# Cross-attention with a neighbour graph: exps over two score banks at once, PV woven into the scores

## The diff under test

The two pairs of PSUM banks (`psA`, `psB`) and (`psS[0]`, `psS[1]`) become one two-bank tensor each. A pair of banks holds two groups of scores, and one exp reads 800 columns over both. There are two pairs in rotation in place of three single banks, so the scores of pair q wait for the exp of pair q - 2, and pair 1 uses `psB` too, which adds a wait on `pts_ready`. TensorE issues score pairs 0, 1 and 2, then PV of group 0, then score pair 3, then PV of groups 1 to 7 in ascending order (before: the even groups, then the odd). ScalarE copies the mask column when the exps of the tile before are through, no longer when its PV is. The memset of `psK[0]` moves ahead of the neighbour search, right behind that of `psK[1]`, with a wait of its own.

```diff
--- before.py
+++ after.py
@@ -162,15 +162,18 @@
 
         def bank(name):
             return es.enter_context(nc.psum_tensor(name, [P, D], F32))
-        psA, psB = bank("psA"), bank("psB")
-        psS = [bank("psS0"), bank("psS1")]
+        psAB = es.enter_context(nc.psum_tensor("psAB", [P, 2, D], F32))
+        psSS = es.enter_context(nc.psum_tensor("psSS", [P, 2, D], F32))
+        psA, psB = psAB[:, 0, :], psAB[:, 1, :]
+        psS = [psSS[:, 0, :], psSS[:, 1, :]]
         psK = [bank("psK0"), bank("psK1")]
         psG = [bank("psG0"), bank("psG1")]
         q_bank = psG[0]
         strip_banks = [psK[0], psS[1]]
         adj_banks = [psB, psS[0]]
         a_banks = [*psS, psA, psG[1]]
-        s_banks = [*psS, psA]
+        s_pairs = [psSS, psAB]
+        NP = NG // 2
         turned_banks = [psS[0], psA]
         w_banks = [psA, psB, psS[0], psK[1], *psG]
 
@@ -621,7 +624,7 @@
                     if not first:
 
                         sc.wait_ge(v_cur_ready, before)
-                        sc.wait_ge(s_done, before * NG)
+                        sc.wait_ge(s_done, before * NP)
                     sc.wait_ge(v_done, before + s)
                     for part in range(2):
                         sc.wait_ge(act_turned, (before + s) * 2 + part + 1)
@@ -662,12 +665,12 @@
                 sc.activation(sq_half[:], psA[:], ACT.Copy).then_inc(sq_ready, 1)
                 with sc.Fori(0, n) as s:
 
-                    sc.wait_ge(pv_done[1], before + s)
+                    sc.wait_ge(p_ready, (before + s) * NP)
                     sc.activation(mask_cur[:], mask_col[:, bass.ds(s * B + b, 1)], ACT.Copy).then_inc(mask_cur_ready, 1)
                     sc.wait_ge(mask_cur_ready, before + s + 1)
-                    for g in range(NG):
-                        sc.wait_ge(s_done, (before + s) * NG + g + 1)
-                        sc.activation(probs[:, g * GH:g * GH + GH, :].rearrange("p h l -> p (h l)"), s_banks[g % len(s_banks)][:, 0:GH * L], ACT.Exp,
+                    for q in range(NP):
+                        sc.wait_ge(s_done, (before + s) * NP + q + 1)
+                        sc.activation(probs[:, q * 2 * GH:(q + 1) * 2 * GH, :].rearrange("p (e h) l -> p e (h l)", e=2), s_pairs[q % 2][:, :, 0:GH * L], ACT.Exp,
                                       bias=mask_cur[:], scale=SCALE / QK_UP ** 2).then_inc(p_ready, 1)
                 if not first:
                     sc.wait_ge(turned_done, b * 2)
@@ -913,7 +916,7 @@
                     if not first:
                         graph_add(b - 1, k)
 
-            def neighbours(b, first, last):
+            def neighbours(b, first, last, in_first):
 
 
                 tiles = None
@@ -924,6 +927,11 @@
                 v.tensor_scalar(neg_maxT[0:NH, :], psK[1][0:NH, 0:L], -1.0, None, ALU.mult).then_inc(neg_max_ready, 1)
                 v.wait_ge(neg_max_ready, b + 1)
                 v.memset(psK[1][:, 0:KC * L], 0.0).then_inc(pv_cleared, 1)
+                if first:
+                    v.wait_ge(v_ready, in_first)
+                else:
+                    v.wait_ge(strip_ready, b * KC + KC - 1)
+                v.memset(psK[0][:, 0:KC * L], 0.0).then_inc(pv_cleared, 1)
                 def result():
 
                     for e in range(2):
@@ -954,8 +962,6 @@
                             tiles = tiles_of(v, b + 1)
                         result_rests()
                     near_difference(b, at)
-                    if at == 0:
-                        v.memset(psK[0][:, 0:KC * L], 0.0).then_inc(pv_cleared, 1)
                     near_marks(b, at)
                 v.wait_ge(o_done, b + 1)
                 v.wait_ge(xr_ready, b + 1)
@@ -987,15 +993,16 @@
 
 
             def body(b, first, last):
-                tiles = neighbours(b - 1, first, False)
+                tiles = neighbours(b - 1, first, False, n0)
                 tile_maxima(b, tiles, False, last)
 
-            tile_maxima(0, tiles_of(v, 0), True, False)
+            n0, before0 = tiles_of(v, 0)
+            tile_maxima(0, (n0, before0), True, False)
             body(1, True, False)
             with v.Fori(2, B - 1) as b:
                 body(b, False, False)
             body(B - 1, False, True)
-            neighbours(B - 1, False, True)
+            neighbours(B - 1, False, True, n0)
 
             def sloped(h):
                 cols = slice(h * HP, (h + 1) * HP)
@@ -1289,30 +1296,44 @@
                     pe.wait_ge(neg_max_ready, b + 1)
                     pe.wait_ge(q_diag_lo_ready, (b + 1) * KC)
                     pe.wait_ge(q_diag_hi_ready, (b + 1) * KC)
-                    for g in range(NG):
-
-                        scores = s_banks[g % len(s_banks)]
-                        pe.wait_ge(p_ready, at * NG + max(g + 1 - len(s_banks), 0))
-                        if scores is psA:
+
+                    def scores(q):
+
+                        pair = s_pairs[q % 2]
+                        pe.wait_ge(p_ready, at * NP + max(q - 1, 0))
+                        if q == 1:
                             pe.wait_ge(sq_ready, b + 1)
-                        for part in range(2):
-                            nc.tensor.matmul(scores[:, 0:GH * L], k_two[:, bass.ds(s, 1), g // 2, g % 2, :].rearrange("p s n -> p (s n)"),
-                                             q_diag[part][:, g].rearrange("p h l -> p (h l)"), start=part == 0, stop=False)
-                        for j in range(GH):
-                            h = g * GH + j
-                            last = nc.tensor.matmul(scores[:, j * L:j * L + L], ident_bf[:, h:h + 1].to_broadcast([P, P]),
-                                                    neg_maxT[:], start=False, stop=j == GH - 1)
+                            if not first:
+                                pe.wait_ge(pts_ready, b * BLOCKS)
+                        for e in range(2):
+                            g = 2 * q + e
+                            for part in range(2):
+                                nc.tensor.matmul(pair[:, e, 0:GH * L], k_two[:, bass.ds(s, 1), q, e, :].rearrange("p s n -> p (s n)"),
+                                                 q_diag[part][:, g].rearrange("p h l -> p (h l)"), start=part == 0, stop=False)
+                            for j in range(GH):
+                                h = g * GH + j
+                                last = nc.tensor.matmul(pair[:, e, j * L:j * L + L], ident_bf[:, h:h + 1].to_broadcast([P, P]),
+                                                        neg_maxT[:], start=False, stop=j == GH - 1)
                         last.then_inc(s_done, 1)
-                    pe.wait_ge(v_cur_ready, at + 1)
-                    pe.wait_ge(pv_cleared, (b + 1) * 2)
-
-                    for g in [*range(0, NG, 2), *range(1, NG, 2)]:
-                        pe.wait_ge(p_ready, at * NG + g + 1)
+
+                    def weigh(g):
+
+                        if g == 0:
+                            pe.wait_ge(v_cur_ready, at + 1)
+                            pe.wait_ge(pv_cleared, (b + 1) * 2)
+                        pe.wait_ge(p_ready, at * NP + g // 2 + 1)
                         for j in range(GH):
                             last = nc.tensor.matmul(psK[g % 2][VC * j:VC * j + VC, (g // 2) * L:(g // 2) * L + L], v_cur[:, g * GH + j, :],
                                                     probs[:, g * GH + j, :], start=False, stop=False, skip_group_check=True)
                         if g >= NG - 2:
                             last.then_inc(pv_done[g % 2], 1)
+
+                    for q in range(3):
+                        scores(q)
+                    weigh(0)
+                    scores(3)
+                    for g in range(1, NG):
+                        weigh(g)
 
                 if not last_batch:
                     if not first:
```

## The program it belongs to

```python
Q = (hidden_states @ Wq.T + bq).reshape(B, L, NH, HD)
K = (vision_features @ Wk.T + bk).reshape(B, Vn, NH, HD)
Vv = (vision_features @ Wv.T + bv).reshape(B, Vn, NH, HD)
scores = jnp.einsum('blhd,bvhd->bhlv', Q, K) / np.sqrt(HD)
scores = jnp.where(mask, scores, -jnp.inf)
attn = jax.nn.softmax(scores, axis=-1)
ctx = jnp.einsum('bhlv,bvhd->blhd', attn, Vv).reshape(B, L, H)
x = layernorm(hidden_states + ctx @ Wo.T + bo) * ln_g + ln_b
...
idx = _knn_indices(xyz, 8)          # xyz is the context, points is x
for i in range(4):
    p = _lrelu(points)
    c = jnp.einsum('oi,bin->bon', w_center[i], p)
    gn = jnp.einsum('oi,bikn->bokn', w_neighbor[i], _group_point(p, idx_t))
    points = (c + gn.sum(axis=2)) / 9.0 + points
```

## The kernel as it stood

| | |
|---|---|
| time, median of 3 runs | 571.24 us (570.27 to 571.38) |
| the profiled execution, time and span | 569.54 us, 567.8 us |
| TensorE matmul (PE) busy | 515.0 us, 91% |
| VectorE (DVE) busy | 406.5 us, 72% |
| ScalarE (ACT) busy | 231.2 us, 41% |
| GpSimd (POOL) busy | 214.2 us, 38% |
| exps: 96 of 400 columns | 595 ns each |

### One profiled run, no edit

One profiled execution on the slowest core, in us unless ns is written; L12 is line 12 of the kernel. 1 busy time (PEld: TensorE's weight loads), 2 busy tenths in 40 slices (PEclk: granted clock), 3 DMA queues, 4 the chain that ended last, 5 costly groups with the idle time before them and its releaser, 6 DMA issues.

```text
span 567.8 us, 14805 instructions
## 1 busy us (share of the span) xinstructions
PE 515.0 (91%) x5368; PEld 376.4 (66%) x5369; DVE 406.5 (72%) x874; ACT 231.2 (41%) x438; POOL 214.2 (38%) x296
## 2 busy tenths in 40 slices
PE   4698889999999999999999999999999999999856
PEld 1487757657787576675777577757765778667545
DVE  4757766876967665387698769876987697856564
ACT  3345456323654216642174217421742175224521
POOL 6000137704760011870297029712971297001000
PEclk9799989999999999999999999999999999999979
DMA  7940003310421000312030204130303030000000
GB/s 249 344 135 3 1 2 119 88 45 16 128 77 46 0 0 14 108 32 108 0 122 31 109 0 122 29 110 0 122 29 111 0 122 16 1 1 14 1 2 14
DMA packets 18659, 35.08 MB, mean 62 GB/s; under 512 B 1660, under 2 KB 1760, under 8 KB 18636
## 3 DMA queue, kind: packets, MB, share of 16 engines
q1 hardware_dynamic: 18636, 34.78, 19.2%
HBM read 33.14 MB, written 1.64 MB: 61 GB/s over the span
## 4 chain that ended last, share of the span: by engine, by line
PE 59%; DVE 17%; issue 14%; ACT 3%; DMA 3%; POOL 1%; DVEq 1%; SPq 1%; POOLq 0%; ACTq 0%
PE psK L1097 9%; PE psB L1078 8%; PE psS L1097 7%; PE psK L1216 6%; PE psK L1225 4%; PE psA L1066 4%; DVE tile_max L884 3%; PE psS L1358 3%; DVE marked L866 2%; DVE near L856 2%; PE psS L1299 2%; DMA ctx<-in_ctx 2%; PE psS L1246 2%; DVE lre L790 1%; POOL ctx_lo L447 1%
## 5 line engine op out<-in xcount | busy, mean ns | idle before, releaser
L447 POOL TENSOR_TENSOR ctx_lo<-ctx,ctx_hi 128x256 f16<-128x256 f32 x168 | 120.3, 752 | 10.9 <-DVE ctx_hi L714 10.9
L503 POOL TENSOR_TENSOR diag<-strip,ident_half 128x128 f32<-128x128 f32 x32 | 20.2, 634 | 177.9 <-ACT strip L567 177.9
L575 ACT ACTIVATE u_hi<-psA 128x400 f16<-128x400 f32 x28 | 14.1, 504 | 108.8 <-PE psA L1066 108.8
L1097 PE MATMUL psK<-ctx_hi 128*128 128x256 f16 (+1 forms) x165 | 53.2, 323 | 0.1
L1097 PE MATMUL psK<-ctx_hi,ctx_lo 128*128 128x256 f16 (+1 forms) x165 | 53.1, 322 | 0.0
L1097 PE MATMUL psK<-ctx_lo,ctx_hi 128*128 128x256 f16 (+1 forms) x165 | 53.1, 322 | 0.0
L884 DVE TENSOR_REDUCE tile_max<-psS 100x4 f32<-100x512 f32 x48 | 30.9, 686 | 24.9 <-PE psS L1246 24.5
L797 DVE TENSOR_TENSOR u_lo<-psA,u_hi 128x400 f16<-128x400 f32 x28 | 16.0, 572 | 40.9 <-ACT u_hi L575 40.9
L1097 PE MATMUL psS<-ctx_hi 128*128 128x128 f16 (+1 forms) x176 | 44.2, 273 | 0.0
L1097 PE MATMUL psS<-ctx_hi,ctx_lo 128*128 128x128 f16 (+1 forms) x176 | 44.2, 272 | 0.0
L1097 PE MATMUL psS<-ctx_lo,ctx_hi 128*128 128x128 f16 (+1 forms) x176 | 44.1, 272 | 0.0
(11 more groups left out here) (288 smaller groups left out, 1336.2 us busy)
## 6 DMA issues: line engine op xcount, KB each, us to landing
ctx<-in_ctx SPq DMA_DIRECT2D x23, 768.0 KB, 4.8
ctx<-in_ctx SPq DMA_DIRECT2D x7, 512.0 KB
xq<-in_x SPq DMA_DIRECT2D x8, 200.0 KB
xr<-in_x SPq DMA_DIRECT2D x8, 200.0 KB
out<-pts SPq DMA_DIRECT2D x8, 200.0 KB
ctx<-in_ctx SPq DMA_DIRECT2D x21, 72.0 KB
k_stash<-in_L_xattn_Wq SPq DMA_DIRECT2D x1, 1024.0 KB, 9.2
k_stash<-in_L_xattn_Wk SPq DMA_DIRECT2D x1, 1024.0 KB, 11.5
```

Source lines behind the costliest of these rows:

```text
L447: piece = pool.tensor_tensor(ctx_lo[0:rows, i + t, cols], landing(c, o)[0:rows, t, cols], ctx_hi[0:rows, i + t, cols], ALU.subtract)
L503: pool.tensor_tensor(diag[:, i * P:i * P + P], strips[i][:, 0:P], ident_half[:], ALU.mult).then_inc(diag_ready, 1)
L1097: last = nc.tensor.matmul(strip_banks[k % 2][:, 0:D - k * P], left[:, c, k * P:k * P + P], right[:, c, k * P:D], start=i + j == 0, stop=False)
```

## On the chip

Slower: a run takes 1.1% more time than it did.

The changed kernel took 576.62 us, median of 4 runs (575.4 to 578.54), against 570.75 us for the kernel before beside it: ratio 1.0111 over all runs, 95% interval 1.0080 to 1.0142 (the two medians alone give 1.0103). It is slower by about 6 us. The profiled execution has a span of 574.5 us (567.8 before).

The account below looks back on a forecast made before the run. The matmul engine was taken to bound the score stage, never waiting for exps. Losses of 1.0 us in five one-tile batches, 3.15 in seven tiles and 0.3 for result copies gave +4.4: 575.6 us, 8 in 10 between 571.5 and 578.5.

Parts of the forecast that it names:

- TensorE-bound, no exp wait to win: Score stage: the matmul engine never waits for exps, a group of four heads taking 0.53 us of it; nothing to win back.
- The double exp's length and the two stalls: Each tile: exp of 800 columns 0.93 us; stalls of 0.1 to 0.2 us at the third pair, 0.3 in late PV.
- The work of the matmul engine is the same: Score stage: TensorE's matmul work was claimed unchanged, with no added cost, only waits now in pairs.
- The pause between tiles stays: Before the next tile's scores: the 0.27 us pause was claimed to be the loop's own and to stay.
- What the moved memset frees: One-tile batches: the earlier memset was claimed to free VectorE about 0.15 us sooner.
- The sum: Whole kernel: 1.0 us from five one-tile batches, 3.15 from seven tiles, 0.3 from result copies; +4.4 us.
- The 0.3 us for the two result copies that come back to back: Last batch, where VectorE idles for the result: two result copies now back to back were claimed to add 0.3 us.
- The other side: Score stage: double exp far below 0.93 us, stalls vanish, about 1.5 us gained, 569.7 us; faster had chance 0.13.

## Looking back

### Why the prediction was right, and where its terms were off

**The outcome.** The change makes the kernel slower (576.62 against 570.75 us; 575.6 had been forecast, in a range of 571.5 to 578.5) because TensorE, the engine that sets the pace of the score stage, now waits for exps that it never waited for, and pays for switching into PV and back. A tile of the score stage (scores, exps and PV, the weighing of the values, for 128 context rows) takes 6.91 us against 6.06: 0.23 us of wait for an exp before the third pair of score banks, 0.24 us before the last PV groups, 0.24 us for switching into PV and back, and 0.12 us more of pause between tiles. That both parts matter is shown by undoing each: with one exp per bank again the kernel takes 570.24 us (1.0011 of before, tiles of 6.27 to 6.33 us), with PV behind all scores again 572.06 us (1.0032, tiles of about 6.5 us), with both undone 568.41 us (0.9967, tiles of 6.01 to 6.07 us). Against the kernel with both undone, the mixing alone costs 0.44%, the double exps alone 0.65%, and both together 1.4%. They cost more together than their sum because the tiles do: over some 6.04 us, 0.26 us by the mixing, 0.46 by the double exps, and 0.87 by both. The wait before the last PV groups is 0.06 us with all of PV behind the scores and 0.24 us when group 0, which had covered part of it, stands between the pairs. Of the twelve tiles' delay a part is then taken up by slack behind the scores. In the batch of three tiles, the way from the row-sum matmul (just ahead of the scores) to VectorE's first reciprocal (of the weighed result) grew by 2.39 us, but the whole batch by 1.45 us only; a 0.43 us wait of TensorE for VectorE behind it is gone.

**TensorE-bound, no exp wait to win: right.** Before, score groups followed each other every 0.51 to 0.53 us with TensorE never idle, and an exp of 595 ns kept up by overlapping the next (two in a row took 1.11 us). ScalarE's busy time fell by 7.4 us and nothing got faster by it.

**The double exp's length and the two stalls: right.** The prediction had TensorE wait twice a tile, as an exp now covers 800 columns. Such an exp was put at 0.93 us, by the difference of two copies; it takes 927 ns. The stall before the third pair was put at 0.1 to 0.2 us and is 0.23; that before the last groups of PV at 0.3 us and is 0.24 (five PV groups in front of it had been put at 0.18 us each; the trace before gives 1.58 / 8 = 0.20, and with that the sum would have said 0.2). Their sum, 0.47 us a tile, is near what had been forecast (0.45). By the Trainium skill, page "ScalarE: Activation LUTs", section "Step-by-step: what each stage is for", ScalarE takes one element per cycle and lane in any function, 0.833 ns each. The trace agrees: (927 - 595) / 400 = 0.83 ns a column.

**"The work of the matmul engine is the same": wrong by 0.24 us a tile.** The matmuls are the same, but moving eight passes of PV between the scores adds one more switch from full-array matmuls in 16-bit types to 128x32 f32 ones and one back. Eight passes should take 0.17 us at the rate of the other PV passes and take 0.31, and a gap of about 0.1 us stands ahead of them. The run with single exps and PV still mixed in shows the price without any stall: 0.2 to 0.3 us a tile. The Trainium skill, page "TensorEngine Tiling (Array Packing)", section "Key Properties", has a rule that would make this: changing the tiling mode drains TensorE. The trace agrees that the switch costs time; it can't tell the mode from the change of type, as both change at once here.

**"The pause between tiles stays": wrong by 0.12 us.** TensorE's pause at the end of the loop over tiles grew from 0.27 to 0.39 us. With the last double exp split in two, the stall near the end of the loop body went and the pause fell back to 0.23 to 0.27 us; with PV behind all scores but the double exp kept it stayed at 0.39 to 0.41, though TensorE's own wait for that exp was down to 0.06 us. So it follows the late wait for an exp, not the mixing. That TensorE's sequencer otherwise runs ahead over the loop's end while PV is queued would explain it; this is argued, not shown.

**What the moved memset frees: wrong, 0.65 us where 0.15 was forecast.** The change also moves the clearing of the second PV bank ahead of VectorE's neighbour search. The forecast counted 0.15 us for it, about the 0.17 us wait of VectorE that it fills. In fact VectorE, with the memset moved alone in the old kernel, reaches the end of its neighbour step 0.65 us sooner in each one-tile batch, as two instructions behind it also got shorter, by 0.15 and 0.29 us. So placed it brings 1.6 us (567.90 against 569.52; 0.9971, interval 0.9952 to 0.9991). In the changed kernel it brings nothing, since TensorE is now the late one there: VectorE idles 0.61 us, and putting the memset back leaves 57.24 us a one-tile batch (57.2 with it).

**The sum: close, by terms that offset each other, and partly by luck.** The growth was 5.9 us between the medians where 4.4 was forecast; that 575.6 came within about 1 us of 576.62 is also owed to the kernel before, which took 570.75 us beside it and not the 571.24 from which the forecast started. A tile lost 0.85 us where 0.45 was forecast. In the three batches with seven tiles 4.4 us of that reached the end, against 3.45 forecast; the rest was taken up by slack. In the five one-tile batches VectorE had hidden 0.6 us of TensorE's delay, and they grew by 0.25 to 0.49 us each, where 0.2 was forecast: a loss twice as big as thought met a freed VectorE four times as far ahead as thought. The 0.3 us for the two result copies that come back to back was 0.19: in the last batch 1.39 us passed from the last PV pass to the first reciprocal, against 1.20. Behind that reciprocal the profiled span grew by another 0.35 us, and there TensorE's granted clock was lower: 0.77 in the 16 us from the reciprocal on (0.86 before), with matmuls of 256 columns that took 0.42 us each at a granted clock of 0.50 of full speed, the lower of its two levels (1.2 GHz), for a stretch of 3.4 us (2.8 us before) and 0.27 us behind it. Whether the change brought this about or chance did is open; the mean granted clock of whole runs differs by as much between runs of the kernel before (0.979 to 0.988).

**The other side.** Slower had a chance of 0.70. The way to be faster was said to be a double exp so short that the stalls vanish, at 569.7 us. A kernel without the stalls, with single exps but PV still mixed in, was at 1.0011 of before (570.24 us beside 570.01, interval 0.9997 to 1.0025): even without them the mixing ate the memset's gain.

### What to carry to other kernels

Merging two instructions on an engine that is not the bottleneck saves its fixed part there and hands the bottleneck a coarser wait: ask how long after its last input the merged instruction ends, and how much other work the waiting engine has for that time. Weaving one kind of matmul into another pays only where there is a stall to fill; price the switches (here 0.24 us for one in and out). When a change has several parts, time each alone: here the smallest one, a memset moved ahead, was the only one seen to help.

### What the runs showed of the hardware

VectorE's subtraction of two SBUF operands (`strip` and `sq_half`, 128x256) took 0.41 us in the batches with several tiles, and 0.67 to 0.93 us in the one-tile batches, where GpSimd was busy with `ctx_lo`. In the batch of three GpSimd stood idle meanwhile: it waited 6.69 us for PV. Three lines of the kernel before show it, two of the batch of three and one of a one-tile batch:

```profile
215.48 0.41 DVE L856 TENSOR_TENSOR near<-strip,sq_half 128x256 f32<-128x256 f32 x1
...
220.81 1.07 POOL L508 COPY v_cur<-v_stash 128x512 f32 x1 [6.69 <-PE psK L1312]
...
340.61 5.73 POOL L447 TENSOR_TENSOR ctx_lo<-ctx,ctx_hi 128x256 f16<-128x256 f32 x8
```

The subtraction of that one-tile batch, at 342.00 us, took 0.82 us. The Trainium skill, page "SBUF — State Buffer", section "Who interferes with whom", says that a VectorE instruction with two SBUF inputs contends with a GpSimd instruction that reads SBUF. The trace agrees: 0.41 against 0.67 to 0.93 us. A second finding hangs on it: with the memset in its old place the subtraction took 0.82 us and the next step with two SBUF operands (`adj` from `marked` and `ident_wide`) 1.07, with the memset moved 0.67 and 0.78, in the middle three one-tile batches; with the memset put back in the changed kernel they were 0.81 to 0.82 and 1.06 to 1.07 again. Where on GpSimd's sequence an instruction falls is a likely cause of that; no run here isolates it. An exp with its source in PSUM cost 0.26 us plus 0.83 ns a column (a line through 595 ns at 400 and 927 ns at 800).
